# One transformer layer on one core: two batches per decoded weight chunk at the start, attention 22 slots behind, and lower weight pieces made by VectorE

## The diff under test

- `STEP` orders the first 32 slots by pairs: two steps of batch 0, the same two steps of batch 1, so that a chunk serves four slots. It is decoded over four slots. Batch 1's sums go to the bank `r_ps`.
- Heads start at slot 22 instead of 5 and are spread evenly over slots 22 to 248: 256 heads on 227 slots, so that 29 of these take two heads. No slot before 22 has a head, and batch 0's queries, keys and values move from ahead of slot 0 to slots 9 to 21.
- `weights_lo` (the lower pieces of a chunk) moves from GpSimd to VectorE; the clearing of `v_pad` moves from VectorE to GpSimd.
- Tokens have two input buffers and three transposed ones, `ffn` two; ScalarE makes `i_hi` in the first 32 slots instead of the first 16; chunks 1 and 2 are loaded ahead of the attention weights.

```diff
-LAG, LATE = 5, 3
-TWICE = (17, 21, 25, 29, 33, 241, 243, 245, 247, 249)
+STEP = [(n % 4 // 2, n // 4 * 2 + n % 2) for n in range(2 * STEPS)] + [divmod(n, STEPS) for n in range(2 * STEPS, STEPS * B)]
 SLOTS = STEPS * B + 6
-def starts():
-    return [n for n in range(LAG, STEPS * B) for _ in range(1 + (n in TWICE))][:STEPS * B]
-START = starts()
+LAG, END = 22, 248
+START = [round(LAG + h * (END - LAG) / (STEPS * B - 1)) for h in range(STEPS * B)]
+LATENT = [START[STEPS * b] - 13 for b in range(B)]
+TOKENS = token_slots()
...
         @block.gpsimd
-            def weights_lo(c):
-                pool.wait_ge(w_hi_done, c + 1)
-                nc.gpsimd.tensor_tensor(w_lo[:, c].rearrange("p a m n -> p (a m n)"),
-                                        wf[:, c % 2].rearrange("p a n -> p (a n)"),
-                                        w_hi[:, c].rearrange("p a m n -> p (a m n)"), ALU.subtract).then_inc(w_ready, 1)
...
         @block.vector
+            def weights_lo(c):
+                dve.wait_ge(w_hi_done, c + 1)
+                nc.vector.tensor_tensor(w_lo[:, c].rearrange("p a m n -> p (a m n)"),
+                                        wf[:, c % 2].rearrange("p a n -> p (a n)"),
+                                        w_hi[:, c].rearrange("p a m n -> p (a m n)"), ALU.subtract).then_inc(w_ready, 1)
...
             def slot(n):
-                c = i // 2 + 2
-                if b == 0 and i % 2 == 0 and c < CHUNKS:
-                    shifted(c)
-                    valued(c)
-                if b == 0 and i % 2 == 1 and c < CHUNKS:
-                    scaled(c)
+                c = n // 4 + 2
+                if c < CHUNKS:
+                    if n % 4 == 0:
+                        shifted(c)
+                    if n % 4 == 1:
+                        valued(c)
+                    if n % 4 == 2:
+                        scaled(c)
...
+                if n == 1:
+                    weights_lo(1)
+                if n % 4 == 3 and c < CHUNKS:
+                    weights_lo(c)
...
-            nc.vector.memset(v_pad[:, :, :, :, :, :].rearrange("p c a t h d -> p (c a t h d)").bitcast(F32), 0.0).then_inc(padded, 1)
             stats(0)
             moments(0)
             shifted(0)
             valued(0)
-            weights_of_attention(0, 0, A_WK)
             scaled(0)
+            stats(1)
+            moments(1)
             tokens_lo(0)
+            weights_lo(0)
             shifted(1)
             valued(1)
-            latent_lo(0)
-            weights_of_attention(1, A_WK, A_WO)
-            queries_lo(0)
+            tokens_lo(1)
             scaled(1)
-            keys_lo(0)
...
         @block.tensor
             def gate_up(n):
-                b, i = divmod(n, STEPS)
+                b, i = STEP[n]
                 if i == 0:
                     pe.wait_ge(x_split, b + 1)
-                if b == 0:
+                if b < 2:
                     pe.wait_ge(w_ready, i // 2 + 1)
```

More of the change, by code:

```diff
@@ L64, in column_of, with token_slots @@
     return 8 * half + 2 * (slot % 4) + slot // 4
-LAG, LATE = 5, 3
-TWICE = (17, 21, 25, 29, 33, 241, 243, 245, 247, 249)
+STEP = [(n % 4 // 2, n // 4 * 2 + n % 2) for n in range(2 * STEPS)] + [divmod(n, STEPS) for n in range(2 * STEPS, STEPS * B)]
 SLOTS = STEPS * B + 6
-def starts():
-    return [n for n in range(LAG, STEPS * B) for _ in range(1 + (n in TWICE))][:STEPS * B]
-START = starts()
+LAG, END = 22, 248
+START = [round(LAG + h * (END - LAG) / (STEPS * B - 1)) for h in range(STEPS * B)]
+LATENT = [START[STEPS * b] - 13 for b in range(B)]
+def token_slots():
+    slots = [-2, -1]
+    for b in range(2, B):
+        n = {2: 15, 3: 33}.get(b, STEPS * (b - 2) + 9)
+        while any(abs(n - used) < 2 for l in LATENT for used in (l, l + 4)):
+            n += 1
+        slots.append(n)
+    return slots
+TOKENS = token_slots()
 def heads_of(n):
@@ L89, in last_head, with used, last_step @@
     return START[STEPS * b + STEPS - 1]
+def used(slots, n):
+    return sum(s < n for s in slots)
+def last_step(b):
+    return max(n for n in range(STEPS * B) if STEP[n][0] == b)
 def layer(nc, x, wq, wkv, wk, wv, wo, packed, scales, out):
@@ L106, in layer @@
         mask = sb("mask", [P, 3 * P])
-        x_in = sb("x_in", [P, TT, D])
+        x_in = sb("x_in", [P, 2, TT, D])
         x_res = sb("x_res", [P, TT, D])
@@ L116, in layer @@
         xn = sb("xn", [P, TT, D])
-        xT_hi = sb("xT_hi", [P, 2, KT, S], F16)
-        xT_lo = sb("xT_lo", [P, 2, KT, S], F16)
+        xT_hi = sb("xT_hi", [P, 3, KT, S], F16)
+        xT_lo = sb("xT_lo", [P, 3, KT, S], F16)
         A_WQ, A_WKV, A_WK, A_WV, A_WO, A_END = 0, 512, 768, 1024, 1280, 1792
@@ L151, in layer @@
         i_lo = sb("i_lo", [P, 4, S], F16)
-        ffn = sb("ffn", [P, TT * D])
+        ffn = sb("ffn", [P, 2, TT * D])
         o_sb = sb("o_sb", [P, TT * D])
@@ L182, in layer @@
         zero_ready, padded = sem("zero_ready"), sem("padded")
-        x_loaded, res_loaded = sem("x_loaded"), sem("res_loaded")
+        x_loaded, res_loaded = [sem("x_loaded0"), sem("x_loaded1")], sem("res_loaded")
         bn_done, aggr_done, stats_ready = sem("bn_done"), sem("aggr_done"), sem("stats_ready")
@@ L216, in load_tokens @@
             def load_tokens(b):
-                if b > 0:
-                    sp.wait_ge(xn_ready, TT * b)
-                sp.dma_start(x_in[:, :, :], x_tok[b]).then_inc(x_loaded, 16)
+                if b > 1:
+                    sp.wait_ge(xn_ready, TT * (b - 1))
+                sp.dma_start(x_in[:, b % 2, :, :], x_tok[b]).then_inc(x_loaded[b % 2], 16)
             def load_chunk(c):
@@ L280, in slot @@
                         transpose_pair(h // 2)
[L281 to L301, removed]
+                if n in (4, 7, 11):
+                    load_chunk({4: 5, 7: 6, 11: 7}[n])
+                for b in range(B):
+                    if b > 1 and n == max(TOKENS[b - 2], 1):
+                        load_tokens(b)
+                    if n == {0: 24, 1: 33, 2: 40}.get(b, STEPS * b + 3):
+                        load_residual(b)
+                    if n == LATENT[b] + 5:
+                        store_queries(b)
+                    if n == LATENT[b] + 6:
+                        store_keys(b)
+                    if n == LATENT[b] + 7:
+                        load_queries(b)
+                    if n == LATENT[b] + 8:
+                        load_keys(b)
+                    if b < B - 1 and n == last_head(b) + 13:
+                        store_out(b)
             load_tokens(0)
+            load_tokens(1)
+            load_chunk(1)
+            load_chunk(2)
             sp.dma_start(aw[:, A_WKV:A_WK].rearrange("p (t c n) -> p t c n", t=KT, c=2),
@@ L346, in norm_tokens @@
                     pool.wait_ge(x_transposed, b)
-                nc.gpsimd.tensor_scalar(xn[:, t, :], x_in[:, t, :], nm[:, t:t + 1], rstd[:, t:t + 1],
+                nc.gpsimd.tensor_scalar(xn[:, t, :], x_in[:, b % 2, t, :], nm[:, t:t + 1], rstd[:, t:t + 1],
                                         ALU.add, ALU.mult).then_inc(xn_ready, 1)
             def intermediate_lo(n):
-                if n < STEPS:
+                if n < 2 * STEPS:
                     pool.wait_ge(i_hi_first, n + 1)
                 else:
-                    pool.wait_ge(i_hi_done, n - STEPS + 1)
+                    pool.wait_ge(i_hi_done, n - 2 * STEPS + 1)
                 nc.gpsimd.tensor_tensor(i_lo[:, n % 4, :], inter[:, n % 2, :], i_hi[:, n % 4, :],
@@ L380, in slot @@
             def slot(n):
-                b, i = divmod(n, STEPS)
                 for h in heads_of(n - 1):
                     pieces_lo(h)
[L384 to L388, removed]
+                for b in range(B):
+                    if n == last_head(b) + 2:
+                        widen(b)
+                    if n == last_head(b) + (6 if b == B - 1 else 7):
+                        attention_lo(b)
                 if 0 < n <= STEPS * B:
                     intermediate_lo(n - 1)
[L391 to L401, removed]
+                for b in range(2, B):
+                    if n == TOKENS[b] - 2:
+                        inverse_deviation(b)
+                        norm_tokens(b, 0)
+                    if n == TOKENS[b] - 1:
+                        norm_tokens(b, 1)
             nc.gpsimd.memset(zero[:, :], 0.0).then_inc(zero_ready, 1)
@@ L420, in _ @@
             norm_tokens(0, 1)
-            weights_lo(0)
-            weights_lo(1)
+            nc.gpsimd.memset(v_pad[:, :, :, :, :, :].rearrange("p c a t h d -> p (c a t h d)").bitcast(F32), 0.0).then_inc(padded, 1)
+            inverse_deviation(1)
+            norm_tokens(1, 0)
+            norm_tokens(1, 1)
             for n in range(SLOTS):
@@ L440, in tokens_hi @@
             def tokens_hi(b):
+                if b > 2:
+                    act.wait_ge(gu_done, last_step(b - 3) + 1)
+                    act.wait_ge(q_done, b - 2)
                 act.wait_ge(x_transposed, b + 1)
```

(192 more changed lines are left out.)

8 lines of the change are left out of this document (removed).

## What the kernel has to compute

```python
x = L0_attn_x                                  # [16, 256, 256] float32
xn = layernorm(x)
x = x + attention(xn, Wq, Wkv, Wk, Wv, Wo) + ffn(xn, gate, up, down)

# attention: 16 heads of 16, keys and values from a latent of 64
q = xn @ Wq;  latent = xn @ Wkv;  k = latent @ Wk;  v = latent @ Wv
mask = (ki <= qi) & ((qi - ki < 128) | (ki < 16))
out = softmax(where(mask, q @ k.T / 4, min)) @ v @ Wo

# ffn: 2048 wide, weights as 4-bit codes with one scale for 32 values
W = LUT[codes] * scales                        # gate, up, down
g = xn @ Wg.T;  u = xn @ Wu.T
inter = (tanh(0.798 * (g + 0.0447 * g**3)) * g * 0.5 + g * 0.5) * u
ffn = inter @ Wd.T
```

## The kernel as it stood

| | |
|---|---|
| time, median of 3 runs | 771.54 us (770.39 to 771.63) |
| profiled execution: time, span | 771.75 us, 769.9 us |
| PE busy | 706.3 us (92%) |
| DVE busy | 642.1 us (83%) |
| ACT busy | 608.3 us (79%) |
| POOL busy | 487.6 us (63%) |
| chain that ended last, by engine | DVE 42%, ACT 24%, issue 15%, PE 7% |

### Profiler output for the unedited kernel

One profiled execution on the slowest core, in us unless ns is written; L12 is line 12 of the kernel. 1 busy time (PEld: TensorE's weight loads), 2 busy tenths in 40 slices (PEclk: granted clock), 3 DMA queues, 4 the chain that ended last, 5 costly groups with the idle time before them and its releaser, 6 DMA issues.

```text
span 769.9 us, 21614 instructions
## 1 busy us (share of the span) xinstructions
PE 706.3 (92%) x7392; PEld 588.4 (76%) x7392; DVE 642.1 (83%) x2325; ACT 608.3 (79%) x1952; POOL 487.6 (63%) x612
## 2 busy tenths in 40 slices
PE   2476789899999999999999999999999999999877
PEld 1354567788888888888888888888888878888666
DVE  4898787888888888888888888888888888888876
ACT  5256788787888888888888888888888888888882
POOL 3188776665667666666667666666667666666663
PEclk9678899999999999999999999999999999999999
DMA  6741485659576776859676775868676685858543
GB/s 180 209 151 22 106 175 128 142 112 193 104 170 127 126 156 101 183 111 192 106 170 126 133 150 95 188 111 192 104 176 121 129 149 102 187 97 193 97 76 69
DMA packets 247537, 105.07 MB, mean 136 GB/s; under 512 B 203780, under 2 KB 241156, under 8 KB 247428
## 3 DMA queue, kind: packets, MB, share of 16 engines
q1 hardware_dynamic: 247148, 102.92, 65.1%
q10 hardware_dynamic: 280, 0.79, 0.4%
HBM read 32.37 MB, written 20.97 MB: 69 GB/s over the span
## 4 chain that ended last, share of the span: by engine, by line
DVE 42%; ACT 24%; issue 15%; PE 7%; DMA 5%; POOL 4%; SPq 2%; DVEq 0%; ACTq 0%; POOLq 0%
DVE chain L729 11%; ACT chain L509 11%; DVE chain L723 10%; ACT probs L491 8%; DVE inter L737 6%; DVE i_hi L744 4%; DMA pT<-p_pieces 4%; PE gu L833 3%; ACT chain L504 3%; DVE nmax L716 2%; DVE probs L716 2%; PE acc L833 2%; POOL i_lo L356 2%; DMA sc<-scales 1%; DVE moved L591 1%
## 5 line engine op out<-in xcount | busy, mean ns | idle before, releaser
L356 POOL TENSOR_TENSOR i_lo<-inter,i_hi 128x256 f16<-128x256 f32 x256 | 178.6, 698 | 243.5 <-DVE i_hi L744 224.5
L833 PE MATMUL gu<-xT_hi,w_hi 128*128 128x256 f16 x1024 | 282.9, 276 | 13.8 <-POOL w_lo L333 7.8
L491 ACT ACTIVATE probs<-probs,nmax 128x128 f32<-128x128 f32 (+1 forms) x512 | 229.5, 448 | 73.6 <-DVE nmax L716 73.2
L833 PE MATMUL gu<-xT_lo,w_hi 128*128 128x256 f16 x1024 | 282.6, 276 | 0.0
L833 PE MATMUL gu<-xT_hi,w_lo 128*128 128x256 f16 x1024 | 282.5, 276 | 0.0
L363 POOL TENSOR_TENSOR p_pieces<-probs,p_pieces 128x384 f16<-128x384 f32 x256 | 237.1, 926 | 10.7 <-ACT p_pieces L430 10.7
L716 DVE CUSTOM_DVE_ANT_0 probs<-sc_ps,mask 128x128 f32<-128x128 f32 (+1 forms) x512 | 178.6, 350 | 10.4 <-PE sc_ps L833 6.7
L729 DVE SCALAR_TENSOR_TENSOR chain<-chain,gu 128x256 f32<-128x256 f32 x256 | 107.6, 421 | 59.6 <-ACT chain L509 58.1
L833 PE MATMUL acc<-w_hi,i_hi 128*128 128x256 f16 x512 | 141.3, 276 | 9.8 <-POOL i_lo L356 9.0
L509 ACT ACTIVATE chain<-chain 128x256 f32<-128x256 f32 x256 | 106.5, 416 | 44.9 <-DVE chain L723 36.5
L833 PE MATMUL acc<-w_lo,i_hi 128*128 128x256 f16 x512 | 140.7, 275 | 0.0
(11 more groups left out here) (79 smaller groups left out, 909.7 us busy)
## 6 DMA issues: line engine op xcount, KB each, us to landing
q_rows<-q_pieces SPq DMA_DIRECT2D x16, 512.0 KB, 3.5
k_rows<-k_pieces SPq DMA_DIRECT2D x32, 256.0 KB, 3.5
q_stack<-q_rows SPq DMA_DIRECT2D x16, 512.0 KB, 5.2
k_stack<-k_rows SPq DMA_DIRECT2D x32, 256.0 KB, 5.6
x_in<-x SPq DMA_DIRECT2D x16, 256.0 KB, 3.4
x_res<-x SPq DMA_DIRECT2D x16, 256.0 KB, 3.2
out<-o_sb SPq DMA_DIRECT2D x15, 256.0 KB, 3.6
pk<-packed SPq DMA_DIRECT2D x7, 384.0 KB
```

What stands on the lines that cost most here:

```text
L356: nc.gpsimd.tensor_tensor(i_lo[:, n % 4, :], inter[:, n % 2, :], i_hi[:, n % 4, :], ALU.subtract).then_inc(i_split, 1)
L491: op = nc.scalar.activation(probs[:, h % 4, c0:c1], probs[:, h % 4, c0:c1], ACT.Exp, bias=nmax[:, h % 2, t:t + 1], scale=-1.0, accum_out=r ...
L833: op = nc.tensor.matmul(out_, w, m, start=begin and j == 0, stop=end and j == len(terms) - 1, skip_group_check=loose)
```

## Measured

Run time went up by 4.4%.

The change makes the kernel slower: 805.07 us (803.74 to 807.07) against 771.41 us (770.39 to 771.63), a ratio of 1.0441 with a 95% interval of 1.0417 to 1.0465.

What follows compares the result with a forecast made beforehand. VectorE was taken to bound the start; 16 us gained there against 26 us for second heads made 10 us slower, less some 4 us at the end: 771.5 + 6, about 777 us, range 762 to 788.

Steps and rivals of the forecast that it cites:

- a slot with one head takes 2.71 us: Long middle stretch of the kernel before: 28.9 matmuls to a slot, so 2.71 us for each slot with one head.
- Second heads: From slot 24 on: 29 slots with two heads against 9, at 1.3 us each, 26 us lost.
- The start: First 24 slots, 83 us of VectorE: slot 24 begins near 108 us, six slots or 16 us gained.
- The end: End of the kernel: the last head falls two slots earlier, which gives back some 4 us.
- The way to the other side: Idle sixth of VectorE and ScalarE takes most second heads at 0.5 us each: about 754 us; chance of faster 0.30.

## Afterwards

### Why the prediction was wrong

The prediction said slower, by 6 us, within 762 to 788; it was 34 us (805.07 against 771.41). The main cause is that the heads put off at the start have to be caught up in slots that are already full (a slot is one feed-forward step with what runs beside it): slots 40 to 236 went from 2.71 to 3.04 us, 64 us in all, against 25 us gained by slot 40. With the same start but one head in each slot (the last in slot 277) those slots took 2.73 us, so 59.5 of the 64.3 us belong to the schedule of the heads and of the work that goes with them. That kernel still took 797.24 us, since 22 slots of heads alone follow its last feed-forward step.

- **The failed step: "a slot with one head takes 2.71 us", carried over to the changed kernel.** It takes 2.91 there, and over 171 slots that is 34 us that the sum did not have. The length of such a slot was taken as a property of the slot. It depended on where the other work of a batch lay, spread over a period of 16 slots. Heads spread over 227 slots make the period 14.2, and pieces that were apart meet: the scaling of one batch's attention output and the lower pieces of a later batch's queries fall into one slot, which then lasts 4.13 us on average. Eleven slots with one head are of this kind, and they hold 15.6 of the 34 us. That second heads slow their neighbours explains little: with two of them in each batch of 16 slots, and two slots without a head, the other slots with one head took 2.76 us, against 2.73 in the same places with one head in each slot (one run).
- **How much of the 34 us would go without that meeting is only partly shown.** With the preparation of a batch moved two slots later the kernel took 793.56 us, 11.5 less, and other slots became longer. The kernel before, with its attention output delayed by two slots so that the two pieces meet, lost 0.7 us a batch in slots 40 to 236, so the rest goes with the shorter period or the second heads. What an ordering without any meeting would leave was not tried.
- **Second heads: right in size.** 1.3 us each was said, 1.19 was measured in 25 slots (30 us). The prediction read this as a difference of two times and named no mechanism. By the trace it is the one score bank: TensorE's weight loads waited for it for 41.6 us between 150 and 700 us, against 4.6 before, in part in slots with one head. No run gave the scores a second bank.
- **The start: right in kind, too small.** Six slots, or 16 us, were to be gained, with slot 24 near 108 us; it began at 103.2, 23.3 us earlier than before. A chunk was priced at 5.42 + 1.75 us of VectorE; it took 2 x 0.61 + 0.99 + 1.86 + 1.76 = 5.83, because the shift and the mask had been lengthened by GpSimd in the kernel before. With the lower weight pieces alone put back on GpSimd the time was 806.08 us, the same: neither engine makes them for nothing. What the other parts of the new start gain each was not tried, nor whether shared chunks need the late heads.
- **The end:** 4 us were said to come back there. After slot 236 6.0 did, but three second heads fewer lie there (2 instead of 5), which the sum had counted already; at 1.2 us each that leaves 2.4.
- **The way to the other side,** second heads at 0.5 us each in the idle sixth of VectorE and ScalarE, did not come about. In the trace the idle time is cut up by short waits on other engines, those around the one score bank among them. A head left out gave back only 0.37 us, where a second head beside it cost 0.97, both in a batch of 16 slots.

### What to carry to other kernels

In a hand-placed pipeline the time of a slot belongs to the placement, not to the slot: before a schedule is stretched or pressed, list what each engine gets in each slot under the new period, and look for two extra pieces in one. Work that is deferred out of a stretch that one engine bounds must be priced where it lands; here catching up the heads put off by 17 slots cost 64 us later, against the 25 that the whole new start had gained. A mean busy share of 84% need not be 16% of room: here a second head cost 1.19 us beside engines that were idle for a sixth of the time.

### What the runs showed of the hardware

GpSimd and VectorE get into each other's way on some operations. In the kernel before, VectorE's pair of shifts took 1.03 us while GpSimd was idle, and 3.36 us when GpSimd's lower pieces ran; VectorE and then GpSimd:

```profile
20.86 1.03 DVE L591 TENSOR_SCALAR moved<-pk 128x768 int32<-128x768 int32 x2 [6.70 <-DMA sc<-scales]
...
42.50 3.36 DVE L591 TENSOR_SCALAR moved<-pk 128x768 int32<-128x768 int32 x2
```

```profile
41.88 3.09 POOL L333 TENSOR_TENSOR w_lo<-wf,w_hi 128x1536 f16<-128x1536 f32 x1
```

The shifts end at 45.86 us, 0.9 after the operation of GpSimd; the mask likewise took 3.86 us instead of 0.96 beside another. It goes the other way too: in the changed kernel GpSimd's `i_lo` (the lower piece of a feed-forward product) takes 1.67 us while VectorE makes lower pieces (36.00 to 37.76 us), and 0.67 at its shortest in that stretch.

```profile
36.62 1.67 POOL L360 TENSOR_TENSOR i_lo<-inter,i_hi 128x256 f16<-128x256 f32 x1 [1.61 <-ACT i_hi L519]
```

The Trainium skill, page "Advanced Engine Details and Errata", section "VectorE Performance Modes", says that GpSimd instructions and VectorE instructions which use two ports interfere with or block each other, since they share a port. The trace of the kernel before agrees, with 3.36 against 1.03 us. That GpSimd is held up beside VectorE's lower pieces rests on the trace of the changed kernel alone.

TensorE's granted clock fell in the kernel with one head in each slot, in its tail of heads alone: TensorE was busy for 4.93 of the 10.9 us before the fall at 749.9 us. In the changed kernel it fell twice in the middle, at 417.7 us, behind two idle times of 0.64 and 1.36 us, and at 441.6, behind 1.04 and 1.00; matmuls then took 0.42 us instead of 0.27. The first line is of the former kernel, the second of the changed one (us, busy of PE, PEld, DVE, ACT and POOL, clock, DMA share, GB/s):

```profile
750.00:760.00 10.00, 5.27 (x62) 2.93 (x61) 4.11 (x23) 7.77 (x28) 5.12 (x6) 0.50 0.69 150
```

```profile
417.00:422.00 5.00, 4.75 (x30) 3.58 (x31) 2.90 (x13) 3.68 (x14) 3.27 (x4) 0.66 0.89 175
```

0.50 is 1.2 of 2.4 GHz. Over 150 to 700 us the changed kernel still had 0.99, so the clock has little part in its loss.
